# The projection of image 1 moved into the attention of image 0, and the stage boundaries rearranged

### What does this kernel compute?

```python
# layer 0
theta, phi, g = conv1x1(inp, w_theta, b_theta), conv1x1(inp, w_phi, b_phi), conv1x1(inp, w_g, b_g)
th = theta.reshape(B, L, W)
ph = jnp.swapaxes(phi.reshape(B, L, W), 1, 2)
gg = g.reshape(B, L, W)
attn = jax.nn.softmax(jnp.matmul(th, ph), axis=-1)      # 8192 x 8192 for each image
o = jnp.matmul(attn, gg).reshape(B, CH, H, W)
x = conv1x1(o, w_out, b_out) + inp
# layer 1, on x as (B, H*W, C)
xn = _ln(xf, norm1_g, norm1_b)
q, k, v = qkv(xn)                                       # 8 x 8 windows, 8 heads
out = softmax(4 * q @ k.T + bias) @ v
img = conv_general_dilated(v as image, gaze_w, 9 x 9, one filter per channel) + gaze_b
xf = shortcut + (out + img) @ proj_w.T + proj_b
h = _ln(xf, norm2_g, norm2_b)
xf = xf + gelu(h @ fc1_w.T + fc1_b) @ fc2_w.T + fc2_b
```

### Which lines change?

The projection of image 1 is cut into its 16 steps, and one step is done in each group of image 0's attention (two in group 14, none in group 15), at fixed units of the group. k, its low part and g have a second buffer. The groups run through both images, so that groups 14 and 15 of image 0 find the maxima of groups 0 and 1 of image 1. Before the first exponential GpSimd also fills the constants of the second buffers. The first matmuls no longer wait for the small weights. The constants and the first two inputs of the window stage are loaded during the non-local stage. In the window stage GpSimd adds the two halves of the channels, and TensorE has one matmul for a mean and one for a variance in place of two each. The convolution's padding is filled at its edges alone, the flip matrix is loaded a stage earlier, and the wait for the stores of the window outputs is in the convolution.

```diff
 PROJ = 4
+APART = 2
+LOOP = (1, GROUPS - 2)
...
+        q1 = sb("q1", [P, LK + APART * GROUP], BF16)
+        q2 = sb("q2", [P, LK + APART * GROUP], BF16)
+        kh = [sb("kh0", [P, LK], BF16), sb("kh1", [P, LK], BF16)]
+        kl = [sb("kl0", [P, LK], BF16), sb("kl1", [P, LK], BF16)]
+        g_sb = [sb("g_sb0", [P, H, VX], BF16), sb("g_sb1", [P, H, VX], BF16)]
...
+        def steps_in(b, g):
+            if b:
+                return []
+            if isinstance(g, int):
+                return {GROUPS - 2: [GROUPS - 2, GROUPS - 1], GROUPS - 1: []}.get(g, [g])
+            return [g]
+        def slot_beside(n):
+            return 1 if isinstance(n, int) and n == STEPS - 1 else 0
+        def x_beside(n):
+            return x_ring[:, slot_beside(n), :, 0:4 * W]
...
+        def next_group(b, g, more):
+            if isinstance(g, int) and g + more >= GROUPS:
+                return b + 1, g + more - GROUPS
+            return b, g + more
...
+            def load_beside(n, landed):
+                sp.dma_start(x_beside(n), x[1].rearrange("(k p) n -> p k n", p=P)[
+                    :, :, bass.ts(n, 4 * W)]).then_inc(landed, 16)
+            def group(b, g):
+                n = b * GROUPS + g
+                sp.wait_ge(y_ready, n + 1)
+                sp.dma_start(x_res[:], x[b].rearrange("(k p) n -> p k n", p=P)[
+                    :, :, bass.ts(g, QT * W)]).then_inc(res_landed, 16)
+                if b == 0 and not (isinstance(g, int) and g >= GROUPS - 2):
+                    sp.wait_ge(beside_values, g + 1)
+                    load_beside(g + 1, beside_landed)
+                sp.wait_ge(y_ready, n + 2)
+                sp.dma_start(x1[b].rearrange("(k p) n -> p k n", p=P)[:, :, bass.ts(g, QT * W)],
+                             y[:]).then_inc(y_stored, 16)
...
+            load(0)
+            with sp.Fori(1, CHUNKS // 2) as i:
+                load(i)
+            sp.wait_ge(g_projected, CHUNKS + 1)
+            load_beside(0, beside_landed)
+            sp.wait_ge(g_projected, CHUNKS + 2)
+            load_beside(STEPS - 1, last_landed)
+            with sp.Fori(0, GROUPS - 2) as g:
+                group(0, g)
+            group(0, GROUPS - 2)
+            group(0, GROUPS - 1)
+            for dst, src in constants:
+                sp.dma_start(dst, src).then_inc(constants_landed, 16)
+            sp.wait_ge(y_stored, 16 * (GROUPS + 1))
+            for k in range(2):
+                sp.dma_start(inputs[:, k], x1[0].rearrange("(k p) n -> p k n", p=P)[
+                    :, :, bass.ts(k, CHUNK)]).then_inc(inputs_landed[k], 16)
+            with sp.Fori(0, GROUPS) as g:
+                group(1, g)
...
+                if b and isinstance(g, int) and g == 0 and p < 8:
+                    pe.wait_ge(beside_split, c + 2)
+                pe.wait_ge(pair_free, (b * GROUPS + g - 1) * PAIRS_G + p + 1)
...
+            def project_beside(n):
+                if slot_beside(n):
+                    pe.wait_ge(last_landed, 16)
+                else:
+                    pe.wait_ge(beside_landed, 16 * (n + 1))
+                for pair_row in range(2):
+                    at = pair_row * 2 * W
+                    for kt in range(KT):
+                        last = nc.tensor.matmul(misc[:, pair_row * 2 * CH:(pair_row + 1) * 2 * CH],
+                                                x_beside(n)[:, kt, at:at + 2 * W], wqk_sb[:, kt],
+                                                start=kt == 0, stop=kt == KT - 1)
+                last.then_inc(beside_projected, 1)
+            def values_beside(n):
+                pe.wait_ge(beside_biased, n + 1)
+                for kt in range(KT):
+                    last = nc.tensor.matmul(misc[:, 0:4 * W], wg_sb[:, kt], x_beside(n)[:, kt], start=kt == 0,
+                                            stop=kt == KT - 1)
+                last.then_inc(beside_values, 1)
...
+                steps = steps_in(b, g)
                 for u in range(UNITS):
                     p = u + LEAD
                     if p < PAIRS_G and following >= 1:
-                        pair(b, g + 1, p)
+                        pair(*next_group(b, g, 1), p)
                     elif p >= PAIRS_G and following >= 2:
-                        pair(b, g + 2, p - PAIRS_G)
+                        pair(*next_group(b, g, 2), p - PAIRS_G)
                     if u == 9 and not first:
                         project_out(b, g - 1)
+                    for i, n in enumerate(steps):
+                        if u == 12 + 8 * i:
+                            pe.wait_ge(y_ready, b * GROUPS + g + 1)
+                            if i:
+                                pe.wait_ge(beside_g_ready, n)
+                            project_beside(n)
+                        if u == 15 + 8 * i:
+                            values_beside(n)
                     if u == 0:
                         pe.wait_ge(acc_copied, b * GROUPS + g + 1)
                     weigh(b, g, u)
                     if u == 28 and following >= 1:
                         pe.wait_ge(y_ready, b * GROUPS + g + 1)
-                        shift_rows(b, g + 1)
+                        if steps:
+                            pe.wait_ge(beside_g_ready, steps[-1] + 1)
+                        shift_rows(*next_group(b, g, 1))
                     n = u + AHEAD
                     if n == UNITS and following >= 1:
                         pe.wait_ge(shift_ready, b * GROUPS + g + 2)
@@ -255,80 +357,82 @@
                         if n < UNITS:
                             score(b, g, 2 * n + k)
                         elif following >= 1:
-                            score(b, g + 1, 2 * (n - UNITS) + k)
+                            score(*next_group(b, g, 1), 2 * (n - UNITS) + k)
...
+            pe.wait_ge(wqk_landed, 16)
...
+            for n in range(STEPS):
+                project(n)
+                if n % 2:
+                    project_values(n // 2)
+                if n >= LAG:
+                    first_max(n - LAG)
+            for m in range(STEPS - LAG, STEPS):
+                first_max(m)
+            pe.wait_ge(ones_ready, 6)
+            pe.wait_ge(g_ready, CHUNKS + 1)
             pe.wait_ge(ident_ready, 1)
...
+            shift_rows(0, 0)
+            pair(0, 1, 0)
+            pe.wait_ge(shift_ready, 1)
+            for u in range(AHEAD):
+                for k in range(2):
+                    score(0, 0, 2 * u + k, fresh=2 * u + k < 3)
+                pair(0, 1, u + 1)
+            pair(0, 1, 4)
+            group(0, 0, True, 2)
+            with pe.Fori(*LOOP) as g:
+                group(0, g, False, 2)
+            group(0, GROUPS - 2, False, 2)
+            group(0, GROUPS - 1, False, 2)
+            with pe.Fori(0, GROUPS - 2) as g:
+                group(1, g, False, 2)
+            group(1, GROUPS - 2, False, 1)
+            group(1, GROUPS - 1, False, 0)
+            project_out(1, GROUPS - 1)
...
+            act.dma_start(wqk_sb[:], wqk.rearrange("(k p) o -> p k o", p=P)).then_inc(wqk_landed, 16)
+            for dst, src in ((bqk_sb[:], bqk), (wg_sb[:], wg.rearrange("(k p) o -> p k o", p=P)), (wout_sb[:], wout),
...
+            def values_high(n):
+                act.wait_ge(beside_values, n + 1)
+                nc.scalar.activation(g_sb[1][:, bass.ts(n, 4), 0:W], misc[:, 0:4 * W].rearrange("p (r w) -> p r w", w=W),
+                                     ACT.Identity, bias=vec_sb[:, VEC["b_g"]:VEC["b_g"] + 1]).then_inc(beside_g_high, 1)
             def group(b, g, first, following):
+                steps = steps_in(b, g)
+                work = [high_parts(1, n, slot_beside(n)) for n in steps]
                 for u in range(UNITS):
                     n = u + 2
                     for k in range(2):
                         if n < UNITS:
                             exponent(b, g, 2 * n + k)
                         elif following >= 1:
-                            exponent(b, g + 1, 2 * (n - UNITS) + k)
+                            exponent(*next_group(b, g, 1), 2 * (n - UNITS) + k)
+                    for i, m in enumerate(steps):
+                        if u == 15 + 8 * i:
+                            act.wait_ge(beside_biased, m + 1)
+                        if u == 16 + 8 * i:
+                            values_high(m)
+                        elif 15 + 8 * i <= u < 20 + 8 * i:
+                            for last in itertools.islice(work[i], 3 if u in (15 + 8 * i, 17 + 8 * i) else 2):
+                                pass
+                            if u == 19 + 8 * i:
+                                last.then_inc(beside_high, 1)
                     if u == 28 and following >= 1:
-                        write_shift(b, g + 1)
+                        write_shift(*next_group(b, g, 1))
                 copy_acc(b, g)
...
+            def shift_and_ones(b):
+                done = 3 * b
+                nc.gpsimd.memset(kl[b][HALF:P, :].bitcast(F32), 0.0).then_inc(ones_ready, 1)
```

(184 more changed lines are left out.)

343 lines of the change are left out of this document (120 added, 223 removed).

### Where does the old version spend its time?

The page is one execution under the profiler, slowest core; times in us unless marked ns, Lnnn a source line. Parts: engine busy times, 40 slices in busy tenths (PEclk is TensorE's granted clock), DMA queues, the critical chain, the costliest instruction groups (busy, mean ns, idle before and its releaser), DMA issues. The chain is left out here.

```text
span 3418.5 us, 93693 instructions
## 1 busy us (share of the span) xinstructions
PE 3247.0 (95%) x35098; PEld 2021.5 (59%) x35456; DVE 2289.6 (67%) x2934; ACT 1732.4 (51%) x2998; POOL 2176.7 (64%) x2409
## 2 busy tenths in 40 slices
PE   7999999999999889999999999969998888999999
PEld 4566666666666546666666666635555886444444
DVE  6888888788886588888888887738776445222222
ACT  7455555555555745555555555535665430333333
POOL 6699999999999669999999999953333000000000
PEclk9999999999999999999999999979999998999999
DMA  2000000000000100000000000032221672010010
GB/s 74 1 8 12 6 6 12 6 6 12 6 6 14 45 2 8 12 6 6 6 12 6 6 12 6 8 86 69 74 74 56 170 208 76 25 37 32 30 37 19
DMA packets 71865, 110.98 MB, mean 32 GB/s; under 512 B 6592, under 2 KB 41920, under 8 KB 71744
## 3 DMA queue, kind: packets, MB, share of 16 engines
q1 hardware_dynamic: 66272, 100.26, 9.8%
q10 hardware_dynamic: 5472, 9.13, 0.8%
HBM read 75.81 MB, written 25.17 MB: 30 GB/s over the span
## 5 line engine op out<-in xcount | busy, mean ns | idle before, releaser
L433 POOL TENSOR_TENSOR p_low<-probs 128x384 bf16<-128x384 f32 x2048 | 1859.4, 931 | 206.2 <-ACT probs L343 127.2
L343 ACT ACTIVATE probs<-sT 128x512 f32<-128x512 f32 x2048 | 1112.4, 595 | 901.3 <-PE sT L200 900.5
L490 DVE TENSOR_REDUCE chunk_max<-s_max 128x1 f32<-128x1024 f32 x960 | 1174.2, 1223 | 365.6 <-PE s_max L190 359.6
L213 PE MATMUL acc<-g_sb,probs 128*128 128x129 bf16 x8192 | 861.9, 221 | 5.1 <-POOL p_low L433 4.4
L215 PE MATMUL acc<-g_sb,p_low 128*128 128x65 bf16 x8192 | 832.6, 193 | 0.0
L213 PEld LDWEIGHTS acc<-g_sb,probs 128*128 128x128 bf16 x8192 | 739.0, 98 | 132.0 <-POOL p_low L433 13.3
L215 PEld LDWEIGHTS acc<-g_sb,p_low 128*128 128x128 bf16 x8192 | 728.9, 98 | 120.4 <-issue 0.6
L200 PE MATMUL sT<-q,kl 128*128 (+1 forms) x2048 | 777.2, 379 | 19.1 <-issue 0.4
L199 PE MATMUL sT<-q,kh 128*128 (+1 forms) x1698 | 645.6, 380 | 0.1
L496 DVE TENSOR_TENSOR p_low<-probs 128x256 bf16<-128x256 f32 x1024 | 541.5, 529 | 61.8 <-ACT probs L343 61.7
L190 PE MATMUL s_max<-kh,q 128*128 128x512 bf16 x1920 | 575.3, 381 | 7.1 <-DVE chunk_max L490 6.8
(11 more groups left out here) (110 smaller groups left out, 2822.0 us busy)
## 6 DMA issues: line engine op xcount, KB each, us to landing
band<-in_taps SPq DMA_DIRECT2D x128, 225.0 KB
x_ring<-in_x SPq DMA_DIRECT2D x16, 512.0 KB, 3.7
x_res<-in_x SPq DMA_DIRECT2D x32, 256.0 KB, 2.8
x_scratch<-y SPq DMA_DIRECT2D x32, 256.0 KB, 2.2
window_x_in<-x_scratch SPq DMA_DIRECT2D x16, 512.0 KB, 3.8
v_sb<-window_vt SPq DMA_DIRECT2D x256, 32.0 KB
o_scratch<-window_o_sb ACTq DMA_DIRECT2D x16, 512.0 KB, 3.3
osum<-o_scratch SPq DMA_DIRECT2D x4, 2048.0 KB, 15.6
```

What stands on the lines that cost most here:

```text
L213: nc.tensor.matmul(out, p_high[:, u % 4, cols], g_sb[:, 2 * u + k, :], start=u == 0 and k == 0 and t % 2 == 0, stop=False, skip_group_chec ...
L343: nc.scalar.activation(probs[:, u % 4, k * GROUP:(k + 1) * GROUP], sT[:, SCORE_BANK[j]], ACT.Exp).then_inc(exped, 1)
L433: last = nc.gpsimd.tensor_tensor(p_low[:, u % 4, cols], probs[:, u % 4, cols], p_high[:, u % 4, cols], ALU.subtract)
L490: nc.vector.tensor_reduce(chunk_max[:, p:p + 1], s_max[:].rearrange("p h n -> p (h n)"), X, ALU.max).then_inc(pair_free, 1)
```

### How long did it take before?

| | us |
|---|---|
| time, median of 3 runs | 3415.24 (3413.06 to 3415.35) |
| time of the profiled execution | 3420.38 |
| its span | 3418.5 |
| TensorE busy | 3247.0 (95%) |
| VectorE busy | 2289.6 (67%) |
| ScalarE busy | 1732.4 (51%) |
| GpSimd busy | 2176.7 (64%) |
| GpSimd, the low part of the probabilities alone (2048 of 931 ns) | 1859.4 |

### What was predicted before the run?

TensorE was taken to bound both changed stages, with GpSimd close behind in the attention. Savings of 32 (non-local), 25 (window), 4 (first matmul) and 7 us (loads, fill, wait) sum to 68 us: 3347 us, between 3315 and 3380.

### What happened to the run time?

Slower: a run takes 0.66% more time than it did.

The changed kernel takes 3438.05 us (median of 4 runs, 3431.86 to 3444.42) against 3415.3 us before. The ratio is 1.0066, with a 95% interval of 1.0049 to 1.0083: slower by 0.7%. Its own runs lie 12.6 us apart, those of before 4.6 us.

A forecast was written before the change was run, and what follows sets the result against it.

The forecast's parts named there:

- The strongest way to slower: Attention groups: TensorE waits for low parts, 7 us lost in each of 16, window stage held by GpSimd's sums: 3430 us.
- a projection step: Image 0's attention groups: each step costs TensorE 2.75 us, 16 steps 44 us.
- 1 us of stalls: Image 0's attention groups: extra VectorE, ScalarE and GpSimd work stalls each group 1 us, 16 us in all.
- Removing the gap between the images: Between image 0's last group and the full matmul rate in image 1: 96 us go.
- The last two groups: End of image 0's attention: they get pairs they lacked and become as long as the others, costing 4 us.
- An earlier first matmul: Start of the kernel: saves 4 us.
- The window stage: TensorE nearly full there; halving means and variances saves 30 us over 16 tiles, counted as 25 for GpSimd's added step.
- the loads made early, the smaller fill and the moved wait: Loading, filling and store-wait changes: together they save 7 us.

### Why was the prediction wrong?

**The sum had no term for fetching instructions again at the loop's jump back, and that term turned the sign.** The forecast was 3347 us, 68 us faster; the kernel became 23 us slower (3438.05 us). The main cause: at seven of the twelve jumps back in image 0's loop, TensorE stands still for about 5.4 us (37.7 us in all, idle time that the profile puts down to no engine). Its branch instruction takes 4.18 to 5.08 us there and 0.21 to 0.23 us at the other jumps, and nine packets of its instruction queue come in each such turn and none in the other turns behind a jump. TensorE then works at a lower granted clock (0.56 and 0.67 in two stretches behind, so mostly at 1.2 GHz), which makes these seven groups 58.2 us longer in the profiled execution. Shown by place alone: with 32 idle instructions (semaphore increments that nothing waits for) ahead of that loop the kernel took 3376.66 us and had no standstill, 1.3% faster than before (0.9874, 0.9857 to 0.989; the kernel before took 3420.59 us beside it). With the same 32 behind the loop it took 3423.8 us, 6.9 us of them the increments' own cost, with 256 ahead 3448.16 us, both with standstills, and with the loop written out, so that it has no jump, 3379.38 us.

The Trainium skill, "Runtime: NRT & Kernel Launch", section "Instruction fetch mechanics", says that instructions are refilled in 16 KiB blocks of 256, that TensorE holds 128 KiB, and that a taken branch to a block outside the current window of two has to wait until it is fetched. The traces agree on the block: 54 packets made 0.88 MB, 16.3 KB each, and 256 instructions further on the fault returned. They do not agree on the window of two for TensorE: with the 32 instructions ahead, the loop's 1562 instructions ran from the second turn to the thirteenth with no instruction packet, and each jump back over six blocks took 0.21 to 0.24 us. By the 128 KiB of that section, an estimate, 2048 instructions are held, eight blocks, and the loop where it stood lay in eight.

Nine packets in each bad turn are one more than the eight blocks. That a block fetched ahead of the loop's end pushes out its first is argued from this and was not shown. It does not seem to be the whole story: with the kernel before moved by 126, 111 and 118 instructions, its loop seems to reach an eighth block too, and no turn stood still (no group of its loops over 65.2 us). Part of this could be read before the change: the one long jump of the kernel before, back to image 1, took 3.48 us where those of its loops took 0.21 to 0.24, with 1.85 us of TensorE's idle time behind it and a granted clock of 0.52 in the next stretch.

**The strongest way to slower had the wrong mechanism, and its time is chance.** The forecast gave 3430 us if TensorE lost 7 us instead of 1 in each of the 16 groups, waiting for the low parts that GpSimd and VectorE make, and if the window stage were held too. Its own terms give more: 6 us more in 16 groups are 96 us, so 3443 us, and 3468 us without the 25 us of the window stage. What came was 7.3 to 9.3 us in seven groups and no such loss in the others, and not one of the long waits names those engines. That the measured 3438.05 us lies near 3430 is luck. With the standstills removed, a projection step lengthens a group by 3.03 us (68.20 less 65.17), against 2.75 us of TensorE's time and 1 us of stalls that I had reckoned: those engines' extra work is nearly absorbed, and 16 steps cost 48.5 us and not 60.

**Removing the gap between the images was right.** 96 us were forecast, and 93.9 us went by the group ends of the kernel with the 32 instructions ahead (159.50 to 65.56), of which 1.4 us came back in the rest of image 1. The slow jump back to image 1 went with it.

**The last two groups were mis-sized.** I took 4 us for making them as long as the others. By the group ends of the kernel before that alone is 10.6 us (62.95 and 56.79 against 65.17). Without its two steps, group 14 went from 62.95 to 66.29 us and group 15 from 56.79 to 67.28 us, 13.8 us together. They had been short because group 14 found maxima for one following group only and group 15 for none.

**The start went the other way.** An earlier first matmul was to save 4 us. It came 7.4 us earlier (5.48 for 12.88), but GpSimd now fills the second buffers ahead of the attention. Timeline of GpSimd, and below it of TensorE, in the changed kernel:

```profile
81.73 3.51 POOL L540 MEMSET kl<- 64x4096 f32 x1 [0.15 <-POOL kl L555]
85.30 6.92 POOL L542 MEMSET kl<- 1x8192 bf16 x1
92.27 0.39 POOL L544 MEMSET g_sb<- 128x64 bf16 x1
```

```profile
92.71 0.61 PE L291 MATMUL misc<-ident_bf,neg_max 128*128 128x128 bf16 x4 [6.83 <-POOL g_sb L544]
```

TensorE waits 6.83 us for the last of these fills and starts these matmuls at 92.71 us; before, it started the same ones at 89.24 us, after 1.71 us of waiting for VectorE. Less its one step, the end of group 0 came 4.3 us later with the 32 instructions ahead (173.93 less 166.61 less 3.03).

**The window stage gave 10 us and not 25.** (It gave 11.9 us in the kernel with the 32 instructions ahead.) Halving the mean and variance matmuls did take their share from TensorE, yet the stage is not paced by TensorE alone. Over 280 us the means and variances of 13 tiles took 14.6 and 13.3 us of TensorE, 1.1 and 1.0 us each where it had been about 1.9, so 1.7 us a tile less, but the time between two tiles' output copies only fell from 21.30 to 20.44 us on average. TensorE's projections now wait 17.4 us in the stretch for ScalarE's `window_xn` and VectorE's `window_xc`, where they waited 8.7 us in one of the same length before. The last two tiles even became 2.7 us longer (36.27 to 38.97 us).

**The rest is of the size forecast, but not firm.** From the last copy of window outputs to the end 9.4 us were saved in the changed kernel and 4.8 us in the one with the 32 instructions ahead; I had 7 us for the loads made early, the smaller fill and the moved wait. Of the 9.4 us, 4.1 lie at the convolution's start: its first matmul comes 5.3 us after that copy and came 9.3 us after it.

All terms with their measured sizes, in the profiled execution of the kernel with the 32 instructions ahead: 4.3 + 48.5 + 13.8 - 93.9 + 1.4 = -25.9 us in the non-local stage, where a saving of 36 us was forecast (32, and 4 at the start), -11.9 us in the window stage and -4.8 us behind it. By the medians the whole kernel was 43.9 us faster than before (3420.59 us beside it). Even without the standstills a third of the forecast gain was missing; they alone turned its sign.

### What carries over to other kernels?

When a change adds or moves instructions ahead of a long hardware loop on an engine, look at the time of each turn and not at the average. Turns that differ though their work is equal, idle time put down to "issue" just behind the jump back, a branch instruction of several microseconds (4.2 to 5.1 here, for 0.2), and packets of the instruction queue in those turns alone point to the loop's place. Shift it by some dozens of idle instructions, or write the loop out, before judging the change itself. Put the idle instructions where the engine waits anyway: they took 0.15 us each.

### What did the runs show of the hardware?

- A loop of 1562 TensorE instructions ran from its second turn to its last with no instruction packet at all when well placed. When placed with 10 in its first block of 256, it fetched nine packets of 16 KB in each bad turn and stood still 5.4 us on average. I had not expected 32 idle instructions to be worth 61 us.
- A loop in the kernel before, moved by 111, 118 or 126 instructions, seems to reach an eighth block (one packet behind its first jump) and had no bad turn: every group of it took 65.2 us. If so, eight blocks alone do not make the fault.
- A jump back of TensorE is an instruction of 0.21 to 0.24 us in the trace when it goes well, and of 4.2 to 5.1 us in the bad turns.
- The bad turns were 7, 7 and 5 of 12 in the three traces that have them. Runs of these kernels lie 12.6 us (4 runs), 42.8 us (10) and 35.6 us (6) apart; with the 32 instructions ahead of the loop, or the loop written out, it was 1.7 and 4.3 us (4 runs each). Spread by itself proves nothing: the kernel before with 96, 126 and 111 idle instructions had no bad turn in its traces and spread by 12.5 to 15.1 us.
- The standstill costs more than itself: the granted clock was 0.56 in the stretch of the standstill's end and 0.67 in the next, and was 1.00 from 755 us on, some 12 us after TensorE's last matmul before the jump.
- Straight-line code was fetched at 57 packets in 690 us with no cost that can be seen: 68.15 us for a group, against 68.20 us in the loop that fetched nothing.
- A semaphore increment alone on TensorE's queue is not free: from the first to the last, 32 of them took 4.8 us and 256 took 39.2 us, 0.15 us each.
